# Queries and keys projected one head per tile, token halves side by side; values scattered on the store

### What is the reference?

```
# x: 4 x 8192 tokens, D = 1024; 16 heads of 64
q = x @ Wq + bq
kv = (x @ Wdown + bdown) @ Wup + bup        # latent of 256
k, v = split(kv per head)                    # rope on q and k: the same for all heads of a token
att = softmax(einsum('bthd,btgd->bthg', q, k) / 8)   # heads against heads, within one token
out = einsum('bthg,btgd->bthd', att, v)
x = layernorm(x + out @ Wout + bout)
h = silu(x @ wg.T) * (x @ wu.T)              # int32 weights / 127, hidden size 3072
x = layernorm(x + h @ wdn.T)
```

### What was edited?

Each use of a projection buffer for queries or keys now holds one head: two matmuls with 64 weight columns each, one for each half of the token groups, write partitions 0 to 63 and 64 to 127 of the same 256 columns. Before, it held two heads by all 512 tokens. One eviction of 128 x 256 then stores a head; even and odd key heads are dealt to VectorE and ScalarE, and every fourth query head to VectorE. So a group has 42 uses of the buffers where it had 26, in a new order, with the first values in the second quarter. `some(1)` now counts an engine's own evictions only. Values are stored by eight DMAs per chunk in place of two, in 128-byte pieces as before, into rows that the load reads whole (2 KB for each partition; before, 128-byte pieces there too). The bias tile becomes wider.

```diff
 QTR = [
-    [("lat", 0, 0), ("lat", 1, 0), ("q", 0, 0), ("q", 1, 0)],
-    [("k", 0, 0), ("q", 2, 0), ("k", 1, 0), ("q", 3, 0), ("k", 2, 0), ("k", 3, 0)],
-    [("v", 0, 0), ("q", 4, 0), ("v", 0, 1), ("k", 4, 0), ("v", 1, 0), ("q", 5, 0), ("v", 1, 1),
-     ("k", 5, 0)],
-    [("v", 2, 0), ("q", 6, 0), ("v", 2, 1), ("k", 6, 0), ("v", 3, 0), ("q", 7, 0), ("v", 3, 1),
-     ("k", 7, 0)],
+    [("lat", 0, 0), ("lat", 1, 0), ("q", 0, 0), ("q", 1, 0), ("q", 2, 0), ("q", 3, 0)],
+    [("k", 0, 0), ("q", 4, 0), ("k", 1, 0), ("v", 0, 0), ("q", 5, 0), ("k", 2, 0), ("v", 0, 1),
+     ("k", 3, 0), ("q", 6, 0), ("k", 4, 0), ("q", 7, 0)],
+    [("q", 8, 0), ("k", 5, 0), ("v", 1, 0), ("q", 9, 0), ("k", 6, 0), ("v", 1, 1), ("q", 10, 0),
+     ("k", 7, 0), ("k", 8, 0), ("q", 11, 0), ("k", 9, 0)],
+    [("v", 2, 0), ("q", 12, 0), ("k", 10, 0), ("v", 2, 1), ("k", 11, 0), ("q", 13, 0),
+     ("k", 12, 0), ("v", 3, 0), ("k", 13, 0), ("q", 14, 0), ("k", 14, 0), ("v", 3, 1),
+     ("q", 15, 0), ("k", 15, 0)],
 ]
...
 def on_act(kind, a):
-    return kind in ("lat", "q", "k")
+    return kind == "lat" or (kind == "q" and a % 4 != 3) or (kind == "k" and a % 2 == 1)
...
 def on_dve(kind, a):
-    return kind in ("k", "v") or (kind == "q" and a % 2 == 0)
+    return not on_act(kind, a)
...
+                        x3 = x[:, :].rearrange("p (c k f t) -> p c f k t", c=8, k=4, f=2)
                         for c in range(8):
-                            mm = pe.matmul(out, wq[:, a * 1024 + c * 128:a * 1024 + (c + 1) * 128],
-                                           x[:, c * 512:(c + 1) * 512], start=(c == 0), stop=(c == 7))
+                            o = (a // 2) * 1024 + c * 128 + (a % 2) * 64
+                            for hf in range(2):
+                                mm = pe.matmul(PR[n % 3][64 * hf:64 * hf + 64, 0:256],
+                                               wq[:, o:o + 64], x3[:, c, hf],
+                                               start=(c == 0), stop=(c == 7))
...
-                        for e in range(1 if on_dve(kind, a) else 2):
-                            i_ = src[64 * e:64 * e + 64, :].rearrange(
-                                "p (k f n t) -> p f k n t", k=4, f=2, t=2)
-                            for hf in range(2):
-                                o = dst[st % 2][64 * hf:64 * hf + 64, :].rearrange(
-                                    "p (k n g t) -> p g k n t", k=4, g=16, t=2)
-                                op = act.activation(o[:, 2 * a + e], i_[:, hf],
-                                                    AF.Identity, bias=bs[64 * e:64 * e + 64, a:a + 1])
-                        op.then_inc(a_pr, 1)
+                        o = dst[st % 2][:, :].rearrange("p (n g t) -> p g n t", g=16, t=2)
+                        act.activation(o[:, a], src[:, 0:256].rearrange("p (n t) -> p n t", t=2),
+                                       AF.Identity, bias=bs[:, a:a + 1]).then_inc(a_pr, 1)
...
-                    todo = [(n0 + j,) + u for j, u in enumerate(uses)]
+                    todo = [(n0 + j,) + u for j, u in enumerate(uses) if on_act(u[0], u[1])]
...
-                    todo = [(n0 + j,) + u for j, u in enumerate(uses)]
+                    todo = [(n0 + j,) + u for j, u in enumerate(uses) if on_dve(u[0], u[1])]
...
-                        sp.dma_start(V[i % 2][:, :].rearrange("p (n d) -> p n d", d=64),
-                                     v_s[i * 128:(i + 1) * 128, :].rearrange(
-                                         "(n t) (g d) -> (t g) n d", t=8, d=64)
-                                     ).then_inc(d_v[i % 2], 16)
+                        sp.dma_start(V[i % 2][:, :], v_s[i, :, :]).then_inc(d_v[i % 2], 16)
...
-                            rows = v_s[c * 128:(c + 1) * 128, :].rearrange(
-                                "(k x) (g t d) -> t k (x g) d", x=2, t=2, d=64)
-                            for t in range(2):
-                                sp.dma_start(rows[t], vtok[c % 2][t:128:2, :].rearrange(
-                                    "p (g d) -> p g d", d=64)).then_inc(d_vs[c % 2], 16)
+                            rows = v_s[c, :, :].rearrange("(b g t) (n d) -> b t n g d",
+                                                          b=4, t=2, d=64)
+                            for b in range(4):
+                                for t in range(2):
+                                    sp.dma_start(rows[b, t], vtok[c % 2][2 * b + t:128:8, :].rearrange(
+                                        "p (g d) -> p g d", d=64)).then_inc(d_vs[c % 2], 16)
```

More of the change, by code:

```diff
@@ L86, in build_nc @@
     wdn_d = nc.dram_tensor("wdn", [128, 24576], I32, kind="ExternalInput")
-    bias_d = nc.dram_tensor("bias", [128, 32], F32, kind="ExternalInput")
+    bias_d = nc.dram_tensor("bias", [128, 48], F32, kind="ExternalInput")
     bv_d = nc.dram_tensor("bv", [128, D], F32, kind="ExternalInput")
@@ L91, in build_nc @@
     y_d = nc.dram_tensor("y", [TPC, D], F32, kind="ExternalOutput")
-    v_s = nc.dram_tensor("v_s", [TPC, D], BF16)
+    v_s = nc.dram_tensor("v_s", [NCH, 128, D], BF16)
     x1_s = nc.dram_tensor("x1_s", [TPC, D], BF16)
@@ L122, in build_nc @@
         C0 = 155648
[L123 to L126, removed]
+        bias = sb("bias_sb", C0, 48, F32)
+        ident = sb("ident", C0 + 192, 128, BF16)
+        odd = sb("odd", C0 + 448, 256, U16)
+        O0 = C0 + 960
         xk = [sb(f"xk{i}", O0 + 4096 * i, 1024, F32) for i in range(3)]
@@ L160, in build_nc @@
         vtok = [vtok0, vtok1]
-        bq, bdl, bk = bias[:, 0:8], bias[:, 8:10], bias[:, 10:18]
-        par, eps = bias[:, 18:20], bias[:, 20:21]
+        bq, bk, bdl = bias[:, 0:16], bias[:, 16:32], bias[:, 32:34]
+        par, eps = bias[:, 34:36], bias[:, 36:37]
         S = E(nc.psum_tensor("S", [128, 2048], F32))
@@ L230, in project @@
                     elif kind == "q":
-                        pe.wait_ge(d_wq[a], 16)
+                        pe.wait_ge(d_wq[a // 2], 16)
+                        x3 = x[:, :].rearrange("p (c k f t) -> p c f k t", c=8, k=4, f=2)
                         for c in range(8):
-                            mm = pe.matmul(out, wq[:, a * 1024 + c * 128:a * 1024 + (c + 1) * 128],
-                                           x[:, c * 512:(c + 1) * 512], start=(c == 0), stop=(c == 7))
+                            o = (a // 2) * 1024 + c * 128 + (a % 2) * 64
[3 more added lines that the diff above has]
+                                               start=(c == 0), stop=(c == 7))
                     elif kind == "k":
@@ L237, in project @@
                         pe.wait_ge(a_pr, a_through(use_no(st, "lat", 1)))
+                        l3 = lat[:, :].rearrange("p (c k f t) -> p c f k t", c=2, k=4, f=2)
                         for c in range(2):
-                            mm = pe.matmul(out, wupk[:, a * 256 + c * 128:a * 256 + (c + 1) * 128],
-                                           lat[:, c * 512:(c + 1) * 512], start=(c == 0), stop=(c == 1))
+                            o = (a // 2) * 256 + c * 128 + (a % 2) * 64
+                            for hf in range(2):
+                                mm = pe.matmul(PR[n % 3][64 * hf:64 * hf + 64, 0:256],
+                                               wupk[:, o:o + 64], l3[:, c, hf],
+                                               start=(c == 0), stop=(c == 1))
                     else:
@@ L376, in evict @@
                 def evict(n, st, kind, a, b):
-                    if not on_act(kind, a):
-                        return
                     src = PR[n % 3]
@@ L473, in _ @@
                         turned(i - 4)
-                    some(8)
+                    some(len(todo))
                     if 1 <= i <= NCH:
@@ L509, in evict @@
                 def evict(n, st, kind, a, b):
-                    if not on_dve(kind, a):
-                        return
                     ve.wait_ge(p_pr, n + 1)
@@ L515, in evict @@
                         if c >= 2 and b == 0:
-                            ve.wait_ge(d_vs[c % 2], 32 * (c // 2))
+                            ve.wait_ge(d_vs[c % 2], 128 * (c // 2))
                         ve.tensor_tensor(vtok[c % 2][:, b * 512:(b + 1) * 512], PR[n % 3][:, :],
@@ L521, in evict @@
                     dst, bs = (Q, bq) if kind == "q" else (K, bk)
[L522 to L528, removed]
+                    o = dst[st % 2][:, :].rearrange("p (n g t) -> p g n t", g=16, t=2)
+                    ve.tensor_scalar(o[:, a], PR[n % 3][:, 0:256].rearrange("p (n t) -> p n t", t=2),
+                                     bs[:, a:a + 1], None, ALU.add).then_inc(v_pr, 1)
                 def pick_odd(c):
@@ L631, in _ @@
                             turn(i, b)
-                        some(1 if b < 3 else 8)
+                        some(1 if b < 3 else len(todo))
                     if 0 <= i - 2 < NCH:
@@ L684, in _ @@
                     if 0 <= i < NCH:
-                        sp.wait_ge(d_vs[i % 2], 32 * (i // 2 + 1))
```

(22 more changed lines are left out.)

### What does the profiler show before the change?

One profiled execution on the slowest core, in us unless ns is written; L12 is line 12 of the kernel. 1 busy time (PEld: TensorE's weight loads), 2 busy tenths in 40 slices (PEclk: granted clock), 3 DMA queues, 4 the chain that ended last, 5 costly groups with the idle time before them and its releaser, 6 DMA issues.

```text
span 1629.4 us, 22430 instructions; the slowest of 8 cores (1616.4 to 1629.4 us)
## 1 busy us (share of the span) xinstructions
PE 1434.8 (88%) x7296; PEld 641.5 (39%) x7296; DVE 694.1 (43%) x1283; ACT 587.2 (36%) x1121; POOL 124.5 (8%) x129
## 2 busy tenths in 40 slices
PE   4658778787787657999999999999999999999998
PEld 1223333233332322444444444444444444444443
DVE  2488888888878751122222222122222122213222
ACT  3457677676777551112122122122121112122121
POOL 2011111212121251000000000000000000000000
PEclk9888889888989777999999999999999999999999
DMA  9737768776674699302002002002002002001001
GB/s 163 135 59 137 115 114 149 129 145 105 136 115 91 139 176 189 60 23 69 1 33 71 0 33 72 0 30 75 1 20 84 1 15 90 0 14 65 0 14 65
DMA packets 170734, 119.46 MB, mean 73 GB/s; under 512 B 137088, under 2 KB 137088, under 8 KB 168448
## 3 DMA queue, kind: packets, MB, share of 16 engines
q1 hardware_dynamic: 157232, 84.97, 21.7%
q0 software_dynamic: 13392, 33.07, 14.0%
HBM read 109.13 MB, written 41.94 MB: 93 GB/s over the span
## 4 chain that ended last, share of the span: by engine, by line
PE 74%; DVE 8%; ACT 7%; issue 6%; DMA 4%; POOL 0%; DVEq 0%; ACTq 0%; SPq 0%; POOLq 0%
PE S L354 20%; PE S L345 20%; PE PR L368 15%; PE X L368 5%; PE PR L233 5%; PE S L299 3%; DVE Sc L537 2%; ACT avn L422 2%; ACT Q L392 2%; DMA wu<-wu 1%; PE PR L228 1%; DVE vtok L517 1%; ACT Sc L404 1%; PE PR L239 1%; PE S L265 1%
## 5 line engine op out<-in xcount | busy, mean ns | idle before, releaser
L354 PE MATMUL S<-x1Tb,wu 128*128 128x512 bf16 x1536 | 364.5, 380 | 7.7 <-DMA wu<-wu 7.7
L345 PE MATMUL S<-x1Tb,wg 128*128 128x512 bf16 x1536 | 364.9, 381 | 6.5 <-ACT x1t L448 6.5
L649 DVE TENSOR_TENSOR h<-S,sil 128x512 bf16<-128x512 f32 x192 | 132.8, 692 | 544.5 <-PE S L354 544.5
L500 ACT ACTIVATE sil<-S 128x512 bf16<-128x512 f32 x192 | 114.6, 597 | 581.7 <-PE S L345 581.7
L368 PE MATMUL PR<-wdn,h 128*128 128x512 bf16 x1152 | 251.3, 379 | 0.0
L354 PEld LDWEIGHTS S<-x1Tb,wu 128*128 128x128 bf16 x1536 | 150.6, 98 | 190.5 <-issue 10.2
L345 PEld LDWEIGHTS S<-x1Tb,wg 128*128 128x128 bf16 x1536 | 150.6, 98 | 189.4 <-issue 9.5
L233 PE MATMUL PR<-xT,wq 128*128 128x512 bf16 x512 | 154.1, 458 | 18.4 <-DVE K L526 11.4
L368 PEld LDWEIGHTS PR<-wdn,h 128*128 128x128 bf16 x1152 | 112.7, 98 | 135.9
L299 PE MATMUL S<-wout,avn 128*128 128x512 bf16 x512 | 123.5, 397 | 2.4 <-ACT avn L422 1.9
L392 ACT ACTIVATE Q<-PR,bias_sb 64x256 bf16<-64x256 f32 x192 | 90.6, 472 | 57.2 <-PE PR L233 55.2
(11 more groups left out here) (60 smaller groups left out, 958.6 us busy)
## 6 DMA issues: line engine op xcount, KB each, us to landing
xk<-x SPq DMA_DIRECT2D x32, 512.0 KB, 4.8
y<-r SPq DMA_DIRECT2D x32, 512.0 KB, 2.6
xT<-xt POOLq DMA_DIRECT2D x8, 1024.0 KB, 14.7
v_s<-vtok SPq DMA_DIRECT2D x64, 128.0 KB, 5.7
V<-v_s SPq DMA_DIRECT2D x32, 256.0 KB, 6.2
x_s<-x SPq DMA_DIRECT2D x32, 256.0 KB, 5.7
x1t_s<-x1t SPq DMA_DIRECT2D x32, 256.0 KB, 6.4
x1Tb<-x1t_s SPq DMA_DIRECT2D x8, 1024.0 KB, 8.0
```

The lines of the kernel that those rows point to most:

```text
L345: mm = pe.matmul(S[:, o:o + 512], wg[:, m * 1024 + j * 128:m * 1024 + (j + 1) * 128], x[:, :, j, :], start=(j == 0), stop=(j == 7))
L354: mm = pe.matmul(S[:, 1024 + o:1536 + o], wu[:, m * 1024 + j * 128:m * 1024 + (j + 1) * 128], x[:, :, j, :], start=(j == 0), stop=(j == 7))
L500: act.activation(sil[m % 2][:, :], S[:, (m % 2) * 512:(m % 2) * 512 + 512], AF.Silu, scale=1.0 / 127.0).then_inc(a_sil, 1)
L649: ve.tensor_tensor(h[:, m * 512:(m + 1) * 512], S[:, 1024 + (m % 2) * 512:1536 + (m % 2) * 512], sil[m % 2][:, :], ALU.mult).then_inc(v_h, 1)
```

### How long did it take before?

| what | value |
|---|---|
| time, median of 3 (lowest to highest) | 1629.33 us (1629.16 to 1631.04) |
| profiled execution | 1631.34 us |
| its span, slowest core | 1629.4 us |
| busy PE / DVE / ACT / POOL | 88% / 43% / 36% / 8% |
| 100 to 500 us: busy PE, DVE, ACT per 100 us | 75 to 80, 82 to 85, 65 to 75 us |
| 100 to 500 us: granted TensorE clock, share of full | 0.86 to 0.91 |
| 700 to 1629 us (feed-forward): PE busy, clock | 99% or more, 1.00 |
| DMA packets, of them under 512 B | 170734, 137088 |

### Faster or slower?

The edit cost 1.3% of the run time.

The kernel after takes 1651.39 us (median), the kernel before 1629.33 us: 1.0128 times as long, 95% interval 1.0108 to 1.0148. It is slower by about 21 us.

The account below looks back on a forecast made before the run. No engine saturated; each attention chunk is a ring of in-order waits. From 1629.3 us, about -4 (net -0.6 us a group, seven groups) and -8 at the start gave about 1617 us, range 1598 to 1641.

Parts of the forecast that it names:

- The third and fourth chunk of a group were to gain 1.5 us each, the second nothing: Attention chunks of a group: halved query and key evictions give 1.5 us less in third and fourth each, nothing in second.
- The first chunk was to be 2.4 us longer: First chunk of each group: VectorE's only eviction, the fourth query head, stands before the sums and waits; about 2.4 us longer.
- The strongest way to a slower kernel: Whole kernel: first-chunk stall costs 17 us, other chunks give nothing, store's wait gives -5 us; about 1641 us; slower 0.25.
- The two column halves were to overlap: Query and key projections on TensorE: twice the matmul columns, but in overlapping column halves, so projection time stays about the same.
- Evictions of twice the partitions were to cost the same: Query and key evictions: 128 x 256 costs about what 64 x 256 does, 0.47 us on ScalarE, 0.49 us on VectorE.
- Half of the 15.83 us for the first store of values was to come back at the start: Kernel start: values projected earlier and further apart, so half of VectorE's 15.83 us hold by the store returns, -8 us.
- The faster load of values was not on the chain: Load of values in the attention part: its speedup was not on the chain, so no term in the sum.

### Why was the prediction wrong?

It said 1617 us, faster, and the kernel takes 1651 us, slower by 1.3%.

**The main cause.** The change puts one head in a use of a PSUM buffer (one filling and emptying of it) where there were two, and there are still three buffers. TensorE then gets only three heads ahead of evictions that stand between the steps of the softmax, where it got six ahead. Measured alone, on a kernel that already had the split matmuls, the halved evictions and the old order, going from two heads per use to one made the seven groups with projections (512 tokens each, in four chunks) 46.6 us longer (447.7 to 494.3 us); TensorE's waits for evictions rose from 9.0 to 13.4 us per group. In the kernel after they are 12.1 us, and the kernel before had 10.2 us. The loss is more than the halved evictions give: with two heads per use these made the same seven groups 26.5 us shorter (474.2 to 447.7 us), and the kernel took 1610 us, 0.987 of the time before. The rest of the new list of uses (its order and its deal to the engines) wins 21.3 us back, and then one eviction in a bad place loses 15.8 us: VectorE's only one in the first chunk of each group, which stands ahead of the sums of the softmax. The sum over the seven groups, in us: 472.5 before, +1.7 split matmuls, -26.5 halved evictions, +46.6 one head per use, -21.3 the rest of the new list, +15.8 the bad place, 488.7 after. These 16.2 us are most of the 17.4 us by which the two profiled spans differ; between the two kernels' medians lie 22 us, and the remainder was not traced. Read as medians over the eight cores, the five steps are +4, -25, +47, -25 and +18 us.

Two limits. The steps were taken in this order, and one head per use was measured alone in the old order only; the new order with two heads per use was not run. And in the step of the halved evictions one engine also empties a whole use, where before two shared most of them.

The steps are taken from the chain of waits: the time from the first scores to the scores of the 29th chunk, behind the last of the seven groups (start us, on the slowest core). Before:

```profile
67.90 1.04 PE S L265 x16
...
540.42 0.64 PE S L265 x16
```

The matmuls split, nothing else changed:

```profile
68.79 0.62 PE S L277 x16
...
543.03 0.64 PE S L277 x16
```

Split matmuls and halved evictions, two heads per use:

```profile
69.34 0.62 PE S L277 x16
...
517.06 0.64 PE S L277 x16
```

The same with one head per use:

```profile
69.33 0.62 PE S L277 x16
...
563.58 0.64 PE S L277 x16
```

The kernel after with one eviction moved:

```profile
68.82 0.62 PE S L276 x16
...
541.74 0.64 PE S L276 x16
```

The kernel after:

```profile
69.92 0.62 PE S L276 x16
...
558.66 0.64 PE S L276 x16
```

Point by point:

- *The third and fourth chunk of a group were to gain 1.5 us each, the second nothing.* This step failed. From scores to scores, the four chunks took 14.2, 16.2, 18.2 and 18.7 us before and 16.6, 17.0, 17.6 and 19.2 us after (last six groups, medians over the eight cores): the second lost 0.8 us, the third gained 0.5 and the fourth lost 0.5. The prediction saw that TensorE runs three buffers ahead, and it saw each use become half as large, but it did not put the two together: three buffers of half the work are half the lead. The Trainium skill says in TensorEngine Tiling (Array Packing), PSUM Bottleneck, "Tiling speeds up TensorE but not PSUM evacuation". The trace shows the second half of this, in that TensorE waited for evictions, up to 3.7 us at a time in the kernel after; it does not show the first, since the split matmuls of four heads took 3.69 us where the full ones took 3.62 us.
- *The first chunk was to be 2.4 us longer, because VectorE's only eviction there stands ahead of the sums and waits for a projection that waits for ScalarE's normalisation.* Right in mechanism and size: the first chunk took 16.6 us where it took 14.2. VectorE stood still for 5.07 us, and with that eviction moved behind the transposes the seven groups were 15.8 us shorter, 2.3 us each in the mean, and the kernel 18 us faster (1633.19 against 1651.39 us). This place alone decides between slower and level with before.
- *The strongest way to a slower kernel was this stall seven times (17 us), nothing from the other chunks, and 5 us back at the start: 1641 us.* This came nearest. The stall cost what it said; but the start gave nothing back, and the other three chunks together lost 0.8 us per group.
- *The two column halves were to overlap, so that projection time stays.* Right: with the matmuls split and nothing else changed, the kernel was 1.0027 times as long (1.0011 to 1.0042).
- *Evictions of twice the partitions were to cost the same.* Right: 475 and 484 ns against 471 and 491 ns.
- *Half of the 15.83 us for the first store of values was to come back at the start, 8 us.* Failed: the first scores came 2.0 us later on the cores shown (69.92 against 67.90 us) and 0.5 us later in the median over the eight cores, which lie between 66.5 and 69.4 us before and between 68.8 and 70.9 us after. The values were ready earlier (the store's first issue at 36.38 us, against 41.90 us before), but the store landed at 60.06 instead of 58.37 us. With the value transfers changed alone it landed at 59.39 us, and with the old transfers behind split matmuls and halved evictions at 60.03 us. So the landing did not follow the issue. The DMA engines' busy share was 1.00 before and 1.01 after from 50 to 55 us, and 0.66 and 0.62 from 55 to 60 us. That the loads of the start, ahead of the store, set its landing is what this suggests; no run took them away.
- *The faster load of values was not on the chain.* Right: with the stores and the load of the values changed alone, the kernel took 0.9992 of the time before (0.9980 to 1.0003).

Left open: how much of the 21.3 us that the new list wins back comes from its order, from the engines that the heads are dealt to, and from each engine counting its own evictions; these were not separated (the transfers of the values, which change there too, gave nothing alone). Little of it is less waiting for evictions: between the old list with one head per use and the new one with the eviction moved, these waits go from 13.4 to 13.0 us per group, while TensorE's matmul time goes from 55.5 to 52.4 us, at a granted clock of 0.88 and 0.91.

### What carries over to other kernels?

When a tile is made smaller, count how much work the fixed number of buffers then holds: the lead of the producer shrinks with the tile, and here that cost 46.6 us where the cheaper evictions gave 26.5 us. Two heads side by side in one buffer kept the cheaper evictions and the lead (1610 us, in the old order). And where an engine works in program order, an eviction belongs behind the steps that others wait for, unless its input is sure to be there: one misplaced eviction per group was worth 2.3 us each time, about half of the 5.07 us of idle time that it showed.

### What was not expected of the hardware?

Two column halves run beside each other at nearly the full rate even in long rows: 64 matmuls of 64 weight columns by 256 tokens take 3.69 us (TensorE's timeline in a first chunk of the kernel with split matmuls and two heads per use; granted clock 1.00):

```profile
391.80 3.69 PE L237 MATMUL PR<-xT,wq 128*64 128x256 bf16 x64
```

That is 115 ns for a pair. The same four query heads in the kernel before, as sixteen full matmuls of 512 columns, at a granted clock of 1.00 too:

```profile
342.59 3.62 PE L233 MATMUL PR<-xT,wq 128*128 128x512 bf16 x16
```

So the halves cost 2% there. The Trainium skill says in TensorEngine Tiling (Array Packing), Key Properties, that different tiles can load weights and multiply in parallel; these rows agree.

The sync queue can be held by one issue: the seventh of eight small stores took 15.03 us to issue in the kernel after, where the first six took 0.61 to 0.79 us each; the DMA engines' busy share was 0.99 to 1.01 from 40 to 55 us. The seventh took 10.04 us in the kernel before with these stores, and 14.74 us in the kernel after with one eviction moved. With two stores in place of eight the time went by in the transfer instead (15.83 us in the kernel before), and the landing hardly moved.
